# Swin attention on eight cores: the order of projections inside a step, and where the first strip's projections stand

## The diff under test

It does three things. In a step's PE program the projections of queries and values now stand ahead of the selectors and the output projection. On ScalarE the copy of a strip's output (`oraw`) moves from behind the probability copies, the exponential and the norm's square to the front of the step. And the first strip begins inside the norm: its queries and keys are projected ahead of the variance product of chunk 5, its values ahead of that of chunk 7; ScalarE stores the queries ahead of the reciprocal square root of chunk 6, and VectorE makes two of the eight key blocks ahead of the last chunk's product. ScalarE also runs a one-element exponential before it stores the first values. `queries_of`, `values_of` and their stores are the old functions, taken out of the stage with `it` and `norms` as arguments.

```diff
@@ -629,6 +629,84 @@
 
+            AT = 4
+
+            def queries_of(pe, it, norms, s, b=AT):
+                pe.wait_ge(s_xn, norms * CH + s + 1)
+                for m in range(2):
+                    rows = slice(m * C, (m + 1) * C)
+                    last = pe.matmul(banks[b + m][:, 0:STRIP], tw[rows, it, TW["qk"]:TW["qk"] + P],
+                                     XN[rows, s * STRIP:(s + 1) * STRIP], start=True, stop=True)
+                last.then_inc(sa["qk"], 1)
+
+            def values_of(pe, it, norms, s, b=AT):
+                pe.wait_ge(s_xn, norms * CH + min(s + 2, CH))
+                for n in range(NW):
+                    w = (s * NW + n) * WIN
+                    for m in range(2):
+                        rows = slice(m * C, (m + 1) * C)
+                        for e in range(2):
+                            a = TW["v"] + e * QUAD
+                            last = pe.matmul(banks[b + m][e * C:(e + 1) * C, n * QUAD:(n + 1) * QUAD],
+                                             XN[rows, w:w + C], tw[rows, it, a:a + QUAD],
+                                             start=True, stop=True)
+                last.then_inc(sa["v"], 1)
+
+            def queries_stored(act, it, s, b=AT):
+                act.wait_ge(sa["qk"], it * NW + s + 1)
+                if s >= 3:
+                    act.wait_ge(sa["s"], it * NI + PAIR * (s - 2) - 1 + 1)
+                for m in range(2):
+                    act.activation(qk[:, s % 3, m, 0:STRIP], banks[b + m][:, 0:STRIP], ACT.Identity,
+                                   bias=tv[:, it, TV["qk"] + m:TV["qk"] + m + 1]).then_inc(sa["qkev"], 1)
+
+            def values_stored(act, it, s, b=AT):
+                act.wait_ge(sa["v"], it * NW + s + 1)
+                if s >= 2:
+                    act.wait_ge(sa["av"], it * NI + PAIR * (s - 1) - 1 + 1)
+                for e in range(2):
+                    rows = slice(e * C, (e + 1) * C)
+                    o = vb[rows, s % 2, :, :].rearrange("p m (x y) -> p m x y", y=QUAD)
+                    v = psum[rows, b:b + 2, 0:NW * QUAD].rearrange("p m (x d) -> p m x d", d=HD)
+                    last = act.activation(o[:, :, :, e * HD:(e + 1) * HD], v, ACT.Copy)
+                last.then_inc(sa["vev"], 1)
+
+            def key_blocks(dve, it, m, heads):
+                dve.wait_ge(sa["qkev"], it * 2 * NW + m + 1)
+                to, rows = slice(m * C, (m + 1) * C), slice((1 - m) * C, (2 - m) * C)
+                for h in heads:
+                    dve.tensor_scalar(kbd[to, 0, h, :], qk[rows, 0, m, 0:STRIP], headmask[rows, h:h + 1], None,
+                                      ALU.mult).then_inc(sa["kbd"], 1)
+
+            def first_strip(it, norms):
+
+                def projected(pe, k):
+                    if k == 5:
+                        if it == 0:
+                            pe.wait_ge(s_fs, 2)
+                            pe.wait_ge(s_fb, 2)
+                            pe.wait_ge(s_w1, 2)
+                            pe.wait_ge(s_id, 4 * 16)
+                            pe.wait_ge(s_x0, CH)
+                        queries_of(pe, it, norms, 0, 0)
+                    if k == 7:
+                        values_of(pe, it, norms, 0, 2)
+
+                def stored(act, i):
+                    if i == 8:
+                        if it == 0:
+                            act.wait_ge(s_tc, 4)
+                        queries_stored(act, it, 0, 0)
+
+                def blocked(dve, k):
+                    if k == CH - 1:
+                        if it == 0:
+                            dve.wait_ge(s_id, 4 * 16)
+                            dve.wait_ge(s_tc, 4)
+                        key_blocks(dve, it, 0, range(2))
+
+                return projected, stored, blocked
+
             def swin_attention(block, it, base, shift, norms):
...
                 @block.tensor
-
-                    if it == 0:
-                        pe.wait_ge(s_fs, 2)
-                        pe.wait_ge(s_fb, 2)
-                        pe.wait_ge(s_w1, 2)
-                        pe.wait_ge(s_id, 4 * 16)
-                    queries_of(0, 0)
-                    values_of(0, 2)
                     pe.wait_ge(s_rs, (norms + 1) * CH)
-                    queries_of(1)
...
@@ -797,6 +846,13 @@
                             last.then_inc(sa["av"], 1)
+                        for s, project in ((queries_in(i), queries_of), (values_in(i), values_of)):
+                            if s is not None:
+                                if i >= 2:
+                                    pe.wait_ge(sa["tev"], at("tev", 2 * NI, 2 * (i - 2) + 1))
+                                elif i == 0:
+                                    pe.wait_ge(sa["qkev"], at("qkev", 2 * NW, 3))
+                                project(pe, it, norms, s)
                         s = behind(i, 2 * PAIR)
                         if s is not None:
                             pe.wait_ge(sa["rcp"], at("rcp", NW, s))
...
                                       start=True, stop=True).then_inc(sa["pj"], 1)
-                        for s, project in ((queries_in(i), queries_of), (values_in(i), values_of)):
-                            if s is not None:
-                                if i >= 2:
-                                    pe.wait_ge(sa["tev"], at("tev", 2 * NI, 2 * (i - 2) + 1))
-                                elif i == 0:
-                                    pe.wait_ge(sa["qkev"], at("qkev", 2 * NW, 3))
-                                project(s)
...
 
                 @block.scalar
...
-
-                    if it == 0:
-                        act.wait_ge(s_tc, 4)
-                    queries_stored(0, 0)
-                    values_stored(0, 2)
-                    queries_stored(1)
+                    act.activation(junk[:, :], junk[:, :], ACT.Exp)
+                    values_stored(act, it, 0, 2)
+                    queries_stored(act, it, 1)
                     for i in range(SLOTS):
+                        s = behind(i, 2 * PAIR - 1)
+                        if s is not None:
+                            act.wait_ge(sa["av"], at("av", NI, PAIR * s + PAIR - 1))
+                            if s:
+                                act.wait_ge(sa["nrm"], at("nrm", NW, s - 1))
+                            act.activation(oraw[:, :], pair_bank(s)[:, 0:STRIP], ACT.Copy).then_inc(sa["oev"], 1)
...
                             act.activation(strip_square(k), stream(k), ACT.Square).then_inc(s_sqa, 1)
-                        s = behind(i, 2 * PAIR - 1)
-                        if s is not None:
-                            act.wait_ge(sa["av"], at("av", NI, PAIR * s + PAIR - 1))
-                            if s:
-                                act.wait_ge(sa["nrm"], at("nrm", NW, s - 1))
-                            act.activation(oraw[:, :], pair_bank(s)[:, 0:STRIP], ACT.Copy).then_inc(sa["oev"], 1)
                         if queries_in(i) is not None:
-                            queries_stored(queries_in(i))
+                            queries_stored(act, it, queries_in(i))
                         if values_in(i) is not None:
-                            values_stored(values_in(i))
+                            values_stored(act, it, values_in(i))
...
 
                 @block.vector
                 def _(dve):
-                    if it == 0:
-                        dve.wait_ge(s_id, 4 * 16)
-                        dve.wait_ge(s_tc, 4)
-                    for m in range(2):
-                        dve.wait_ge(sa["qkev"], at("qkev", 2 * NW, m))
-                        to, rows = slice(m * C, (m + 1) * C), slice((1 - m) * C, (2 - m) * C)
-                        for h in range(HALF):
-                            dve.tensor_scalar(kbd[to, 0, h, :], qk[rows, 0, m, 0:STRIP], headmask[rows, h:h + 1], None,
-                                              ALU.mult).then_inc(sa["kbd"], 1)
+                    key_blocks(dve, it, 0, range(2, HALF))
+                    key_blocks(dve, it, 1, range(HALF))
...
                         dve.tensor_copy(X[:, TOK:TOK + base], X[:, 0:base]).then_inc(s_cp, 1)
+                projected, queries_copied, blocked = first_strip(it, norms)
                 layer_norm(block, norms, STRIP, lambda k: xcols(base + k * STRIP, STRIP),
                            lambda k, r: into_windows(k, shift, strip(k), r), ready=strip_ready, plain=strip,
+                           between=projected, also=queries_copied, early=blocked,
                            var_banks=(6, 7) if shift else (4, 5))
                 swin_attention(block, it, base, shift, norms)
                 layer_norm(block, norms + 1, STRIP, lambda k: xcols(base + k * STRIP, STRIP),
```

More of the change, by code:

```diff
@@ L668, in swin_attention @@
                 SLOTS = NI + 8
-                AT = 4
                 def pair_bank(s):
@@ L696, in _ @@
                 def _(pe):
-                    def queries_of(s, b=AT):
-                        pe.wait_ge(s_xn, norms * CH + s + 1)
```

(10 more changed lines are left out.)

## What the kernel has to compute

```python
def _swin_block(x, p, shift, rpi, amask):
    h = _layernorm(x, p['n1g'], p['n1b']).reshape(B, H, W, C)
    if shift > 0:
        h = jnp.roll(h, (-shift, -shift), axis=(1, 2))
    xw = _window_partition(h)
    qkv = (xw @ p['qkv_w'].T + p['qkv_b']).reshape(B_, N, 3, NH, HD).transpose(2, 0, 3, 1, 4)
    q, k, v = (qkv[0], qkv[1], qkv[2])
    attn = jnp.einsum('bhnd,bhmd->bhnm', q * SCALE, k)
    attn = attn + p['rpb'][rpi].transpose(2, 0, 1)[None]
    ...
    attn = jax.nn.softmax(attn, axis=-1)
    o = jnp.einsum('bhnm,bhmd->bhnd', attn, v).transpose(0, 2, 1, 3).reshape(B_, N, C)
    o = o @ p['proj_w'].T + p['proj_b']
    ...
    x = shortcut + h.reshape(B, H * W, C)
    y = _layernorm(x, p['n2g'], p['n2b'])
    y = jax.nn.gelu(y @ p['w1'].T + p['b1'], approximate=False)
    return x + y @ p['w2'].T + p['b2']
```

## Baseline

| what | value |
|---|---|
| time, median of 3 runs | 879.76 us (878.76 to 879.9) |
| the profiled execution's own time | 878.13 us |
| its span (slowest core) | 876.2 us |
| spans of the eight cores | 869.5 to 876.2 us |
| PE busy | 775.5 us, 89% |
| ScalarE (ACT) busy | 564.1 us, 64% |
| VectorE (DVE) busy | 483.0 us, 55% |
| GpSimd (POOL) busy | 281.3 us, 32% |
| mean granted PE clock, by core | 0.958 to 0.964 |
| chain that ended last, share of PE / ACT / DVE / issue | 73% / 12% / 7% / 5% |

### One profiled run, no edit

How to read it: one execution, slowest core, us unless ns; L and a number is a source line. 1 busy time by engine, 2 the same in 40 slices (tenths; PEclk the granted TensorE clock), 3 DMA queues, 4 the chain that set the end, 5 groups by cost and what they waited for, 6 DMA issues and landing times.

```text
span 876.2 us, 22006 instructions; the slowest of 8 cores (869.5 to 876.2 us)
## 1 busy us (share of the span) xinstructions
PE 775.5 (89%) x8959; PEld 453.6 (52%) x8959; DVE 483.0 (55%) x819; ACT 564.1 (64%) x1092; POOL 281.3 (32%) x273
## 2 busy tenths in 40 slices
PE   5978888979788898997999899989989996999994
PEld 2536666633466665354844574476358433543442
DVE  5566566634665665357573674559165756353342
ACT  1466666667566665766777667776767776355662
POOL 4054444401444454021510060033006100254663
PEclk9979999979699999899999999999999999799998
DMA  4150000000000000001000000000000000546862
GB/s 93 10 192 18 17 18 16 3 0 1 15 18 17 18 13 2 1 1 50 2 1 1 1 2 0 1 2 1 1 1 1 1 1 1 106 108 122 156 140 50
DMA packets 31914, 26.29 MB, mean 30 GB/s; under 512 B 19829, under 2 KB 30453, under 8 KB 31654
## 3 DMA queue, kind: packets, MB, share of 16 engines
q1 hardware_dynamic: 31422, 24.78, 12.6%
q10 hardware_dynamic: 392, 0.09, 0.0%
HBM read 20.08 MB, written 1.81 MB: 25 GB/s over the span
## 4 chain that ended last, share of the span: by engine, by line
PE 73%; ACT 12%; DVE 7%; issue 5%; POOL 1%; DMA 1%; POOLq 0%; ACTq 0%; DVEq 0%; SPq 0%
PE psum L234 9%; PE psum L395 8%; PE psum L386 7%; PE psum L764 6%; PE psum L1656 5%; PE psum L1665 4%; PE psum L1230 3%; ACT prob L860 3%; PE psum L1241 3%; PE psum L1144 2%; ACT probT L853 2%; PE psum L746 2%; PE psum L1219 2%; PE psum L789 2%; PE psum L1361 2%
## 5 line engine op out<-in xcount | busy, mean ns | idle before, releaser
L943 POOL TENSOR_TENSOR ssb<-ssb,smax 128x784 f32<-128x784 f32 x64 | 96.1, 1502 | 122.5 <-DVE smax L918 122.5
L234 PE MATMUL psum<-KS,spread 128*128 128x396 f32 (+1 forms) x240 | 99.4, 539 | 8.0 <-ACT KS L247 2.8
L253 ACT ACTIVATE rs<-psum,rows 128x396 f32<-128x396 f32 (+1 forms) x128 | 74.5, 590 | 49.4 <-PE psum L234 45.4
L1723 ACT ACTIVATE hid<-psum,mv 128x396 f32<-128x396 f32 x128 | 65.3, 592 | 34.5 <-PE psum L1656 34.5
L853 ACT ACTIVATE probT<-psum 128x392 f32<-128x392 f32 x128 | 57.1, 495 | 45.5 <-PE psum L764 45.5
L764 PE MATMUL psum<-ident,prob 113*128 113x113 f32 x512 | 65.8, 274 | 21.9 <-issue 18.0
L1321 POOL TENSOR_TENSOR qs<-raw,qm 99x512 f32<-99x512 f32 x16 | 17.2, 1077 | 205.2 <-DVE qm L1291 205.2
L386 PE MATMUL psum<-XN,w1p 64*128 64x396 f32 (+1 forms) x384 | 75.8, 520 | 5.8 <-ACT hid L415 3.5
L1744 DVE SCALAR_TENSOR_TENSOR pos<-psum,mv,KS 128x396 f32<-128x396 f32 x64 | 40.0, 630 | 71.8 <-PE psum L1665 62.3
L415 ACT ACTIVATE hid<-psum,lv 128x396 f32<-128x396 f32 x128 | 63.4, 611 | 21.7 <-PE psum L386 21.7
L764 PEld LDWEIGHTS psum<-ident,prob 113*128 113x128 f32 x512 | 52.7, 147 | 43.7 <-issue 29.0
(11 more groups left out here) (215 smaller groups left out, 1535.1 us busy)
## 6 DMA issues: line engine op xcount, KB each, us to landing
KS<-moe_weights SPq DMA_DIRECT2D x128, 99.0 KB, 3.6
Y<-qk SPq DMA_DIRECT2D x224, 12.2 KB
lw<-in_lin_w SPq DMA_DIRECT2D x4, 512.0 KB, 8.6
pos<-in_positions SPq DMA_DIRECT2D x1, 1584.0 KB, 9.6
out<-raw SPq DMA_DIRECT2D x14, 99.0 KB
tw<-in_tok_w SPq DMA_DIRECT2D x2, 512.0 KB, 5.3
rel<-in_rpb_rev SPq DMA_DIRECT2D x49, 3.1 KB, 2.5
mw<-in_moe_w SPq DMA_DIRECT2D x1, 520.0 KB
```

Source lines behind the costliest of these rows:

```text
L234: pe.matmul(banks[var_banks[k % NV]][:, 0:width], spread[:, :], square_of(k), start=True, stop=True).then_inc(s_var, 1)
L253: act.activation(rs[:, (it * CH + k) % RS, 0:width], banks[var_banks[k % NV]][:, 0:width], ACT.Abs_reciprocal_sqrt, bias=eps).then_inc(s_r ...
L943: pool.tensor_tensor(ssb[:, i % 3, :, :], ssb[:, i % 3, :, :], smax[:, i % 3, :].unsqueeze(2).broadcast_to([P, U, WIN]), ALU.subtract).the ...
L1723: act.activation(hid[:, i % 8, :], banks[UP[i % 4]][:, 0:CW], ACT.Gelu, bias=mv[:, MV["f1"] + e:MV["f1"] + e + 1]).then_inc(sm["gelu"], 1)
```

## Timing with the edit

New time over old: 0.9855, so faster.

The changed kernel takes 866.5 us (866.64 and 866.45) against 879.26 us (878.71 to 879.9); the ratio is 0.9855 with a 95% interval of 0.9831 to 0.9879, so it is 1.45% or 12.7 us faster. The median of all its four runs, 901.33 us, can't be set beside this, since in two of them one die ran at a lower clock (0.81 to 0.86), as it did in some executions of the kernel before too (up to 968 us). The profiled executions differ by 11.5 us (878.13 to 866.64), the mean of the eight spans by 11.2 us (873.05 to 861.85): some 1.2 to 1.5 us of the 12.7 us are in no trace. The forecast was 870.3 us, 867 to 876: right in direction, but the gain was under-read and the time lies just outside the range.

The account below looks back on a forecast made before the run. The prediction took the tensor engine to set the time in the swin attention. Its terms, 14 - 3.5 + 1 - 2 = 9.5 us saved, gave 870.3 us, range 867 to 876, with faster at 0.90.

Parts of the forecast that it names:

- The main cause: Attention stages: moved products cover PE's waits after queries' (0.69 us) and values' projections (0.84 us); 14 us saved in all.
- The tight fit: Values' store of 1.20 us against output projection 0.85 us plus scores 0.52 us: its wait should just vanish.
- the price of the early oraw copy: ScalarE, step after the values: oraw copy delays probabilities and exponential 0.35 us in five strips per stage, 3.5 us lost.
- The gain at a stage's end: At each attention stage's end the oraw copy runs ahead of a norm square: some 0.5 us gained, 1 us in all.
- The early first strip: Norm before each stage: two key blocks start early, last normalisation some 1.5 us later; 1 us lost per stage, 2 us.
- The strongest rival: ScalarE, with copy and store before the exponential, becomes pacer, returns all 14 us, head costs 2: 882 us; slower 0.05.

## Afterwards

### Why the prediction was wrong, and where it was right

The forecast was 870.3 us, with a range of 867 to 876, a gain of 9.5 us; the changed kernel took 866.5 us against 879.26, a gain of 12.7 us.

**The main cause was named rightly.** The tensor engine waited twice in a full strip before transposes could write the two banks that ScalarE was still emptying: 0.69 us after the queries' projection and 0.84 us after the values', 7.0 us in a stage. With the projection ahead of the selector product (1.06 us) or the output projection (0.85 us), that product runs during the store. With this order alone put into the kernel before, the kernel took 0.9848 (0.9822 to 0.9875) of its time, all of the change's gain (0.9855), and a full strip fell from 14.8 to 13.20 us. With the queries alone moved ahead a strip took 14.05 us, with the values alone 13.96 us.

**The tight fit held.** The values' store takes 1.2 us, and 0.85 us of output projection with 0.52 us of scores were to cover it. In the changed kernel the store runs from 92.39 to 93.58 us, and the transposes start at 93.69, right behind the scores.

**The step that failed is the price of the early oraw copy.** On ScalarE the copy of a strip's output now stands ahead of the probability copies, and the forecast charged 0.35 us for it in five strips of each stage, 3.5 us in all, against 1 us gained at the ends of the stages: 2.5 us net. Measured, the copy costs 0.11 us a strip, 1.1 us in all. A strip at full clock, from one values' projection to the next, takes 14.79 us in the kernel before and 14.90 us with the early copy alone, 13.31 us in the changed kernel and 13.20 us with the copy alone put back (medians of eight cores). The whole kernel with the early copy alone took 1.0005 (0.9994 to 1.0016) of its time, which leaves no room for a loss of 2.5 us. What the next instruction waits is the spacing of the starts, less the time that it would have waited anyway. The changed kernel with the copy put back shows that time (timeline, core 7):

```profile
104.98 0.59 ACT L913 ACTIVATE psb<-psum,pbias 128x392 f32<-128x392 f32 x1
...
105.73 0.89 ACT L881 ACTIVATE probT<-psum 128x392 f32<-128x392 f32 x2 [0.16 <-PE psum L813]
```

The first probability copy waits for its transposes and starts 0.75 us after psb, the store of a finished output projection. In the changed kernel psb starts at 93.62, oraw at 94.10 and this copy at 94.48, 0.86 us after psb: 0.11 us later, though 0.49 us of work went in. Whole durations laid end to end behind the store would have it start at 93.58 + 0.59 + 0.49 = 94.66 us, 0.3 us late; the forecast does not show its working, but its 0.35 us is of that size. The Trainium skill ("ScalarE: Activation LUTs", What ACT_TABLE_LOAD costs) says that ScalarE instructions that follow each other overlap by some 93 ns; the trace comes near it, with 0.59 - 0.48 and 0.49 - 0.38 = 0.11 us.

**The gain at a stage's end came, but not everywhere.** At the end of the first stage of the kernel before, on core 5, the chain of waits goes through a norm square (KS) and then the copy:

```profile
175.39 0.46 issue
175.85 0.52 ACT KS L867
176.37 0.40 ACT oraw L873
...
177.61 1.32 PE psum L804 x8
```

In the changed kernel, on core 7, the copy comes first, then the reciprocals (rcp) and the selectors (L860):

```profile
170.84 0.46 issue
171.31 0.50 ACT oraw L880
171.83 0.78 DVE rcp L950
172.66 1.15 PE psum L860 x8
```

From the issue to the selectors this is 1.82 us; before, it was 2.22 us (175.39 to 177.61), so 0.4 us was gained, not the 0.5 us foreseen. On core 1 of the changed kernel the same selectors took longer:

```profile
171.10 1.91 PE psum L860 x8
```

The granted clock tells why (the columns of the windows are us, busy us and number of PE instructions, PEld, DVE, ACT and POOL the same, then the clock, DMA share and GB/s), core 1 of the changed kernel:

```profile
168.00:172.00 4.00, 2.13 (x27) 1.35 (x16) 0.77 (x1) 1.92 (x4) 0.98 (x1) 0.91 0.00 0
172.00:176.00 4.00, 2.67 (x7) 1.25 (x6) 0.57 (x1) 0.63 (x2) 0.00 (x0) 0.50 0.00 0
```

PE was busy for only half of the first stretch, and the clock fell in it to its lower level, half speed, so that eight products that take 1.15 us on the other core take 1.91 us here. The 0.4 us saved ahead of them is lost again where the fall meets them.

**The early first strip cost what was forecast**, 2 us, but not quite in the way that was forecast: the first scores came 0.85 us later, and those of the second stage, counted from the end of the first, 1.12 us later. Two of the eight key blocks were to start early and the last normalisation 1.5 us later. The projections and the store of the queries stand between the chunks of a norm whose engines alternate, so the norm itself is delayed: the two blocks start hardly earlier (48.80 us instead of 48.94, mean of eight cores), the last normalisation, which VectorE now puts between the blocks, starts 2.15 us later, and the blocks end 0.86 us later (first stage). The scores wait for them. With 1.5 us, as forecast, the blocks would by estimate have ended 0.65 us sooner and the loss would have been 0.2 us, so that the size of this term came out is partly luck. With this part alone put into the kernel before, the two stretches grew by 0.56 and 1.36 us; the whole kernel's ratio, 1.0014 (0.9983 to 1.0045), is too wide to show it.

**The sum, with what was measured.** The two attention stages were to give 14 - 3.5 + 1 = 11.5 us and gave 6.28 + 7.19 = 13.5 us. The copy's term was 2.4 us too large: 3.5 us against ten strips of 0.11 us. The waits gave 14.79 - 13.20 = 1.59 us a full strip, where 0.69 + 0.84 = 1.53 was expected, and the 0.5 us of a stage's end was 0.4. With 1.1 and 0.8 us in place of 3.5 and 1 the forecast would have been 14 - 1.1 + 0.8 - 2 = 11.7 us saved, about 868 us. The mean span fell by 11.2 us and the profiled execution by 11.5; the time fell by 12.7 us, and what made up that last us no trace shows. So the mis-sized term explains why the gain was under-read, and not the whole of the distance. Sums over a stage are too coarse to price the copy: with it put back they were 0.64 and 0.55 us shorter, with it alone moved ahead 0.69 us shorter and 0.09 us longer.

**The strongest rival didn't come about.** ScalarE was to become the pacer and return all of the gain. What it holds up is one step of a strip, in which the transposes wait for the exponential: 1.5 us a stage, against 7.0 us of waits before, and 0.6 us of the 1.5 stands with the copy put back too.

### What to carry to other kernels

When an engine waits because a neighbour still empties its banks, look in the same step for work of that engine which has other operands and put it behind the product that starts the emptying; here two products of about 1 us covered two waits of 0.69 and 0.84 us, and a strip became 1.59 us shorter. Price an instruction that is put into a row of ScalarE instructions by the spacing of starts in the trace, less the time that the next one would have waited anyway, and not by its duration (here 0.11 us for a copy that lasts 0.49 us). Read such a small price from strips that repeat at full clock, and not from the sum of a stage. Moving a head of work into a stage that already alternates closely between engines pushes that stage out: read the end of the last thing awaited (the key blocks, 53.36 us against 52.50) and not the start of the moved one.

### What the runs showed of the hardware that was not expected

At a stage's start the tensor engine runs at the lower of its two clocks for a long stretch, in both kernels. The windows of PE (us, busy us and number of PE instructions, granted clock, DMA share, GB/s), core 5 of the kernel before:

```profile
44.00:52.00 8.00, 7.80 (x84) 1.00 0.91 293
52.00:60.00 8.00, 4.23 (x57) 0.72 0.66 211
60.00:68.00 8.00, 6.93 (x132) 0.50 0.07 20
68.00:76.00 8.00, 7.23 (x191) 0.92 0.08 21
```

and core 7 of the changed kernel:

```profile
44.00:52.00 8.00, 7.24 (x82) 1.00 0.82 205
52.00:60.00 8.00, 4.44 (x42) 0.79 0.91 289
60.00:68.00 8.00, 6.07 (x112) 0.66 0.15 49
68.00:76.00 8.00, 7.30 (x213) 0.91 0.08 21
```

It falls in the stretch in which PE has waited for the key blocks (busy 4.2 of 8 us) and does not come back for good before about 69 us, though PE is busy for 6.9 of the 8 us from 60 to 68 in the kernel before. The same transposes take 1.74 us there and 0.99 us later.

With the values' projection moved ahead, PE shows more short stalls inside groups of products that had begun. Counted are those above 0.15 us in the projections and in the products with the probabilities, from 75 to 350 us, over eight cores. The kernel before has 6, with the early copy alone there are 5, with the first strip's move alone 2, with the queries' projection alone moved 4. With the values' alone moved there are 13, with both moved 13, in the changed kernel 18, and 10 in it with the copy put back. They stand at seven places of the program. And each of the 71 stalls in the eight kernels' traces ends 1.2 to 1.6 us after a packet of queue q8, which the profile calls an instruction queue, has landed (read from the packets in the traces); such packets come 6 us apart on average. So the engine most likely waited there for its instructions; no run was made to separate it, and why the early values bring more of them is open. In the changed kernel these stalls are 0.8 us a core, in the kernel before 0.3. The Trainium skill ("Runtime: NRT & Kernel Launch", Instruction fetch mechanics) tells that an engine's instructions are refilled in blocks of 16 KiB by a queue of their own. The trace agrees in the size: q8 moved 72 packets of 16,384 bytes, 1.18 MB.
